# A two-layer graph network on one core: filler rows, sort layout, weight loads and first sums rearranged

### Which function is being tuned?

```python
# x (6250, 256), src, dst, edge_type_16 (100000,), Wf, Wb (16, 256, 256)
def typed_pass(feat, W, bias, src, dst, etypes, norm, n):
    proj = einsum('ni,rio->rno', feat, W)
    m = (proj[etypes, src] + bias) * norm[:, None]
    return segment_sum(m, dst, n)
h = relu(layernorm(x))
s = h @ loop_weight
x = x + 2 * s + self_bias + typed_pass(h, Wf, bf, src, dst, ...) + typed_pass(h, Wb, bb, dst, src, ...)
h = relu(layernorm(x))
g = (h @ W1).reshape(N, 8, 32)
e = leaky_relu((g * att_src).sum(-1)[src] + (g * att_dst).sum(-1)[dst], 0.2)
e = exp(e - segment_max(e, dst, N)[dst])
alpha = e / segment_sum(e, dst, N)[dst]
x = x + segment_sum(alpha[:, :, None] * g[src], dst, N) + b1
```

### What was edited?

- A filler place p, t asks for row 700 p + t of the table instead of the last row (in the attention for that number divided by 16).
- The sort keeps ten bits of a key's place in the free axis in both layouts, of which the middle ones are common to both: levels 1 to 10 run before the first turn, and each sort has 15 turns. There is at most one turn in a block.
- The loads of the small weights are issued after block 1's stores, no longer ahead of block 0's.
- In stage two the first 16 tiles are summed before the loop and ahead of the wait for the backward weights; the products of a block go with the sums of the next 16 tiles.
- The last division inverts 6 blocks first, and its groups are cut another way.

```diff
-    TURNS = 2 * (LOGN - 7) + 1
+    FREE = LOGN - 7
+    TURNS = 2 * (LOGN - FREE) + 1
...
-        self.hist = [(0, 3), (6, 13)]
-        self.first = [(3, 6), (26, 29)]
+        self.hist = [(0, 4), (6, 13)]
+        self.first = [4, 24]
         self.segments = 30
+        self.low = [{4: (1, 5), 5: (5, 7), 6: (7, 8), 7: (8, 9), 8: (9, 10), 9: (10, 11)},
+                    {25: (1, 5), 26: (5, 7), 27: (7, 8), 28: (8, 9), 29: (9, 10), 30: (10, 11)}]
-        for b in list(range(5, 5 + self.TURNS)):
-            self.turns_at[0][b] = 1
-        for b in range(29, 48):
-            self.turns_at[1][b] = 2 if b in (29, 32) else 1
+        for s in range(2):
+            b0 = max(self.low[s])
+            for b in range(b0, b0 + self.TURNS):
+                self.turns_at[s][b] = 1
+        self.in_b = {k: 3 for k in range(self.FREE + 1, LOGN + 1)}
+        self.in_b.update({LOGN - 2: 2, LOGN - 1: 2, LOGN: 1})
...
-            sp.dma_start(wl[:, :, :], ...)                # and the eight other small loads
+            def load_weights():
+                sp.dma_start(wl[:, :, :], ...)
...
                 table_rows(0, b)
+                if b == 1:
+                    load_weights()
...
+            for s in range(2):
+                pool.iota(sidx[s][:, 0:T], pattern=[[-1, T]], base=LOW, channel_multiplier=-APART).then_inc(spread_ready, 1)
...
+            sum_tiles(0, 0, False)
             for g in range(GR):
                 pe.wait_ge(w_in[g], 32)
             pe.wait_ge(rel_copied, 8 * NB)
-            with pe.Fori(0, NB) as it:
+            with pe.Fori(1, NB + 1) as it:
                 sum_tiles(0, it, True)
-            with pe.Fori(NB, IT2) as it:
+            with pe.Fori(NB + 1, IT2) as it:
                 sum_tiles(0, it, False)
...
                 if i and i % 2 == 0:
-                    for j in range(6, -1, -1):
+                    for j in range(9 - plan.in_b[k], -1, -1):
                         step(j)
                 elif i:
...
+                    for j in range(plan.in_b[k]):
+                        step(9 - j)
...
-                link(V.tensor_scalar(sidx[s][:, 0:T], tmp, float(N * R - 1), None, ALU.min), wait=False)
+                link(V.scalar_tensor_tensor(index, tmp, float(N * R - 1), index, ALU.is_gt, ALU.mult))
+                link(V.tensor_tensor(index, tmp, index, ALU.subtract), wait=False)
...
+            invert(0, 6, True)
...
+                if b0 == 0:
+                    invert(DVE_BLOCKS, NB, False)
+                    dve.sem_inc(den_ready, 1)
+                    invert(6, DVE_BLOCKS, True)
```

More of the change, by code:

```diff
@@ L53 @@
 class SortPlan:
-    TURNS = 2 * (LOGN - 7) + 1
+    FREE = LOGN - 7
+    TURNS = 2 * (LOGN - FREE) + 1
     def __init__(self, nb):
         self.nb = nb
-        self.hist = [(0, 3), (6, 13)]
-        self.first = [(3, 6), (26, 29)]
+        self.hist = [(0, 4), (6, 13)]
+        self.first = [4, 24]
         self.segments = 30
+        self.low = [{4: (1, 5), 5: (5, 7), 6: (7, 8), 7: (8, 9), 8: (9, 10), 9: (10, 11)},
+                    {25: (1, 5), 26: (5, 7), 27: (7, 8), 28: (8, 9), 29: (9, 10), 30: (10, 11)}]
         self.turns_at = [[0] * nb for _ in range(2)]
-        for b in list(range(5, 5 + self.TURNS)):
-            self.turns_at[0][b] = 1
-        for b in range(29, 48):
-            self.turns_at[1][b] = 2 if b in (29, 32) else 1
[L73 to L76, removed]
+        for s in range(2):
[4 more added lines that the diff above has]
+        self.in_b.update({LOGN - 2: 2, LOGN - 1: 2, LOGN: 1})
+        steps = [self.FREE * (self.FREE + 1) // 2]
+        for k in range(self.FREE + 1, LOGN + 1):
+            steps += [k - self.FREE + self.in_b[k], self.FREE - self.in_b[k]]
         self.given, self.taken = [], []
@@ L127, in build @@
     HALVES = T // HALF
+    APART = 700
+    assert APART * (P - 1) + T <= N * R
     DA = D + 1
@@ L142, in build @@
     DVE_BLOCKS = NB - 15
-    DVE_GROUPS = [(b, min(OB, DVE_BLOCKS - b)) for b in range(0, DVE_BLOCKS, OB)]
-    POOL_GROUPS = [(b, min(4, NB - 1 - b)) for b in range(DVE_BLOCKS, NB - 1, 4)] + [(NB - 1, 1)]
+    DVE_GROUPS = [(0, 2), (2, 4)] + [(b, min(OB, DVE_BLOCKS - b)) for b in range(6, DVE_BLOCKS, OB)]
+    POOL_GROUPS = [(DVE_BLOCKS, 2)] + [(b, min(4, NB - 1 - b)) for b in range(DVE_BLOCKS + 2, NB - 1, 4)] + [(NB - 1, 1)]
     GR = R // 2
@@ L323, in build @@
         sorted_out = sem("sorted_out")
+        spread_ready = sem("spread_ready")
         hT_in = sem("hT_in")
@@ L427, in _ @@
             load_x(2)
[L428 to L435, removed]
+            def load_weights():
+                sp.dma_start(wl[:, :, :], wloop.rearrange("(c i) o -> i c o", i=P)).then_inc(w_all, 16)
+                for c in range(2):
+                    sp.dma_start(w1x[:, c, 0:DH].rearrange("p (h f) -> p h f", f=F1)[:, :, 0:F_HEAD],
+                                 w1[c * P:(c + 1) * P, :].rearrange("i (h f) -> i h f", h=H)).then_inc(w_all, 16)
+                for j, b in enumerate((bself, bf, bb, b1)):
+                    sp.dma_start(bias_rows[:, j, :], b.partition_broadcast(P)).then_inc(w_all, 16)
+                for j, b in enumerate((att_src, att_dst)):
+                    sp.dma_start(att_rows[:, j, :], b.rearrange("h f -> (h f)").partition_broadcast(P)).then_inc(w_all, 16)
             def table_rows(s, it):
@@ L650, in _ @@
                         features(b + 1)
-                    if g == 2 and (len(turns) == 2 or b in plan.soon):
+                    if g == 7 and turns:
                         take_turn(*turns[0])
-                    if g == 7 and turns and b not in plan.soon:
-                        take_turn(*turns[-1])
                     if h0 <= b < h1 and g < per and (b - h0) * per + g < NB:
@@ L689, in _ @@
                 forward_one_hots(g)
-                if g % 2 == 0 and g // 2 < NB:
-                    features_again(g // 2)
+                if g % 2 == 0 and 0 < g // 2 <= NB:
+                    features_again(g // 2 - 1)
                 if g >= HALVES - 2:
@@ L861, in _ @@
                             turn_features(b + 1)
-                    if g == 2 and (len(turns) == 2 or b in plan.soon):
+                    if g == 7 and turns:
                         turn(*turns[0])
-                    if g == 7 and turns and b not in plan.soon:
-                        turn(*turns[-1])
                     if g == 5 and 0 < b - plan.segments <= NSEG:
@@ L893, in sum_tiles @@
                     if nodes and k == 0 and u == 1:
-                        pe.wait_ge(hT_again, it + 2)
+                        pe.wait_ge(hT_again, it + 1)
                     if nodes and k == 0 and u % 2:
-                        relations(it, u // 2)
+                        relations(it - 1, u // 2)
                     if nodes and k and u == 7:
                         own_rows(it)
+            sum_tiles(0, 0, False)
             for g in range(GR):
@@ L1111, in low_levels @@
                 for k in range(first, end):
-                    if k == 7:
+                    if k == plan.FREE:
                         v = keys[home[0]]
                         link(V.tensor_scalar(v, v, turn_sign[:, 0:1], None, ALU.mult))
-                        opening(6)
+                        opening(k - 1)
                     elif k > 1:
@@ L1126, in piece @@
                     home[0] = plan.taken[i - 1]
+                k = plan.FREE + (i + 1) // 2
                 if i and i % 2 == 0:
-                    for j in range(6, -1, -1):
+                    for j in range(9 - plan.in_b[k], -1, -1):
                         step(j)
                 elif i:
-                    k = 8 + i // 2
+                    at = k - 1 - plan.FREE
                     if k < LOGN:
-                        opening_by_turns(k - 8)
+                        opening_by_turns(at)
                     else:
-                        opening(k - 8)
-                    for j in range(k - 9, -1, -1):
+                        opening(at)
+                    for j in range(at - 1, -1, -1):
                         step(j)
+                    for j in range(plan.in_b[k]):
+                        step(9 - j)
                 assert home[0] == plan.given[i], (s, i)
@@ L1142, in unpack @@
                 dve.wait_ge(turn_back, 2 * (s + 1) * TURNS)
-                key = keys_i[plan.taken[-1]][:, 0:T]
+                dve.wait_ge(spread_ready, 2)
+                key = keys_i[plan.taken[-1]].rearrange("p (m h) -> p h m", h=P)[:, 0:T // 8, :]
                 tmp = keys_i[plan.given[-1]][:, 0:T]
-                link(V.tensor_scalar(tmp, key, LOW, None, ALU.bitwise_and))
-                link(V.tensor_scalar(sidx[s][:, 0:T], tmp, float(N * R - 1), None, ALU.min), wait=False)
+                part = tmp.rearrange("p (h m) -> p h m", m=8)
+                link(V.tensor_scalar(part, key, LOW, None, ALU.bitwise_and))
+                index = sidx[s][:, 0:T]
```

(29 more changed lines are left out.)

### What did one profiled run look like?

One profiled execution on the slowest core, in us unless ns is written; L12 is line 12 of the kernel. 1 busy time (PEld: TensorE's weight loads), 2 busy tenths in 40 slices (PEclk: granted clock), 3 DMA queues, 4 the chain that ended last, 5 costly groups with the idle time before them and its releaser, 6 DMA issues. The chain is left out here.

```text
span 4137.3 us, 49230 instructions
## 1 busy us (share of the span) xinstructions
PE 3466.3 (84%) x11150; PEld 2028.7 (49%) x11150; DVE 2497.2 (60%) x5624; ACT 1804.5 (44%) x4081; POOL 2417.9 (58%) x2558
## 2 busy tenths in 40 slices
PE   6999999799999999986777787777757777777774
PEld 2444444455555555543333343333445555555553
DVE  9557767455555555544444444443747787787787
ACT  2754343333333333343333333334346665555663
POOL 1000000277777777777777777777277777777773
PEclk9999999899999999987777767776778898787887
DMA  5444333566666666664333333334354444444456
GB/s 183 162 159 157 145 152 151 188 209 209 209 209 209 209 209 209 209 160 114 112 111 111 112 111 112 111 111 103 73 162 138 139 140 138 139 139 138 138 137 117
DMA packets 251791, 625.41 MB, mean 151 GB/s; under 512 B 55909, under 2 KB 114553, under 8 KB 251634
## 3 DMA queue, kind: packets, MB, share of 16 engines
q0 software_dynamic: 119808, 330.72, 30.0%
q1 hardware_dynamic: 131826, 292.95, 19.3%
HBM read 395.40 MB, written 228.06 MB: 151 GB/s over the span
## 5 line engine op out<-in xcount | busy, mean ns | idle before, releaser
L560 POOL DMA_INDIRECT arena<-table,sidx x1664 | 1576.3, 947 | 1317.6 <-DMA table<-wreg 769.7
L892 PE MATMUL bank<-arena 128*128 128x257 f32 x3328 | 1191.7, 473 | 282.2 <-DMA arena<-table,sidx 208.3
L892 PEld LDWEIGHTS bank<-arena 128*128 128x128 f32 x3328 | 663.5, 222 | 899.5 <-issue 509.9
L876 PE MATMUL bank<-wreg,hT 128*128 128x512 f32 x1568 | 740.3, 594 | 0.0
L826 PE MATMUL bank<-wreg,hT 128*128 128x512 f32 x1568 | 697.3, 598 | 15.9 <-ACT wreg L614 14.8
L1307 DVE TENSOR_TENSOR wreg<-wreg,bank 128x257 f32 x832 | 351.9, 423 | 594.2 <-PE bank L892 494.0
L1307 DVE TENSOR_TENSOR arena<-arena,bank 128x257 f32 x832 | 350.0, 421 | 361.5 <-PE bank L892 196.0
L1443 DVE TENSOR_TENSOR arena<-arena,bank 128x264 f32 x832 | 355.1, 427 | 199.3 <-PE bank L983 184.8
L826 PEld LDWEIGHTS bank<-wreg,hT 128*128 128x128 f32 x1568 | 293.0, 192 | 349.2 <-issue 346.6
L614 ACT COPY wreg<-bank 128x512 f32<-128x512 f32 x392 | 229.7, 586 | 413.7 <-PE bank L826 392.3
L876 PEld LDWEIGHTS bank<-wreg,hT 128*128 128x128 f32 x1568 | 294.5, 190 | 214.8 <-issue 196.4
(11 more groups left out here) (198 smaller groups left out, 3513.5 us busy)
## 6 DMA issues: line engine op xcount, KB each, us to landing
table<-wreg SPq DMA_DIRECT2D x392, 512.0 KB, 2.9
arena<-table,sidx POOLq DMA_INDIRECT x1664, 2.8
wreg<-locd SPq DMA_DIRECT2D x52, 512.0 KB
xin<-hTd SPq DMA_DIRECT2D x98, 128.0 KB, 2.5
gtab<-arena SPq DMA_DIRECT2D x49, 132.0 KB, 1.7
hTd<-hT SPq DMA_DIRECT2D x49, 128.0 KB, 2.6
wreg<-segd SPq DMA_DIRECT2D x52, 96.5 KB
arena<-gtab,sidx POOLq DMA_INDIRECT x288, 2.8
```

Of the source, the lines that this page charges most:

```text
L560: pool.indirect_dma_start(rows[:, t % 16, 0:D], None, table[s], bass.IndirectOffsetOnAxis(sidx[s][:, t:t + 1], 0)).then_inc(gathered[t % 1 ...
L876: mm = nc.tensor.matmul(bank[g % 2][:, :], hT[:, 0, c, :], wrel[:, 2 * g:2 * g + 2, c, :], start=(c == 0), stop=(c == 1))
L892: nc.tensor.matmul(bank[4 + u % 4][:, 0:DA], oh[:, u, :], rows[:, u, 0:DA], start=True, stop=True).then_inc(agg_done, 1)
```

### What were the times without the change?

| what | value |
|---|---|
| time, median of 3 runs | 4139.34 us (4136.81 to 4139.8) |
| profiled execution: its time, its span | 4139.12 us, 4137.3 us |
| granted TensorE clock, mean over the span | 0.869 |
| busy: PE, DVE, ACT, POOL | 3466.3, 2497.2, 1804.5, 2417.9 us |
| 100 to 400 us (stage one): PE busy | 300 of 300 us |
| 400 to 500 us (stage one, both sorts): PE busy | 91.06 of 100 us |
| 800 to 1700 us (stage two): PE busy | 900 of 900 us |
| 1820 to 2800 us (stage three): PE, POOL busy | 750.02, 737.45 of 980 us |
| 3040 to 4000 us (attention): PE, DVE, POOL busy | 728.10, 753.40, 727.84 of 960 us |

### What did the forecast say?

It took stages one and two as bound by TensorE, stage three and the attention by GpSimd's gathers, one in 1.25 us. Gains of 12, 12, 8, 12, 11, 3, 7 and 0 sum to 65 us: 4074 us, between 4054 and 4098.

### Faster or slower?

New time over old: 0.9831, so faster.

The changed kernel takes 4064.93 us (median of four runs, 4061.95 to 4074.38), the kernel before 4138.08 us beside it: a ratio of 0.9831, 95% interval 0.982 to 0.9843, or 73 us less. The profiled execution has a span of 4062.7 us against 4137.3 us, 74.6 us less, with a mean granted clock of 0.88 (0.869 before).

A forecast was written before the change was run, and what follows sets the result against it.

The forecast's parts named there:

- The start: Start of stage one: with small loads moved, TensorE's 14.79 us gap all but closes; 12 us gained.
- The turns: Stage one's sort: twelve fewer turns give 12 us, no more blocks with two turns 8 us.
- The seam of stages one and two: TensorE's 20.71 us wait for backward weights: summing 16 tiles there gains 12 us.
- The rival: Stage one: VectorE 4 us late to each of 30 turns, adding 120 us, near 4194 us; chance of slower 0.03.
- Fillers in stages two and three: Last tiles of both stages: the lag of filler gathers goes, 11 us in stage three, 3 us in stage two.
- Fillers in the attention: End of the attention: a gather landing after 15.48 us speeds up, VectorE partly busy meanwhile; 7 us gained.
- The last division: Final division after the attention: it keeps its work, so 0 us.

### Why was the prediction right, and where its terms were off?

**The main cause.** The 73 us have two causes of about equal size, each shown by undoing it alone in the changed kernel. The new sort takes twelve turns and the waits for VectorE off TensorE, which is busy nearly all of stage one: with the sort of before put back the kernel took 4096.13 us, 31.2 us more. Fillers with rows of their own let the gathers at the ends of the stages land at the pace of their issue: with fillers asking for one common row again it took 4094.53 us, 29.6 us more. A third, summing 16 tiles ahead of the products, is worth 9.9 us (4074.82 us without it). The start gives 5.4 us by the two traces; no run undid it alone. These make 76 us where 73 were measured: they overlap, as the old sort's 31.2 us include some 5 us in which its counting ate the start's gain, and each is a difference of medians that is good to a few us.

**The time: right.** 4074 us was forecast, between 4054 and 4098, and 4064.93 measured. The gain is 8 us larger than the 65 us of the sum, and that small miss is made of larger ones that partly cancel; that the total lies so near is in part luck. In the traces 29.0 us went by the end of stage one, 31.5 us in stages two and three, and 14.6 us in the attention and the last division, and the short node stage lost 0.4.

**The start: mis-sized, 5.4 us for 12.** The step was that moving the small loads out of the first stores' way all but closes the 14.79 us gap of block 0. It shrank to 5.34 us, and this rest is not the small loads': with them moved on to block 6 it is 5.13 us. And issued behind block 1's stores, from 56.57 to 63.4 us, the loads hold block 2's stores: ScalarE waits 7.41 us for a free stage buffer, which holds products until they are stored, and TensorE 5.24 us, and its next 16 products take 10.16 us where 16 take 7.03 elsewhere. The prediction priced the loads' old place and put the new one at nothing. With the loads issued behind block 6's stores the kernel took 4066.48 us, no less: the gap came again behind them, 5.45 us. By the Trainium skill, "DMA: Bandwidth & Descriptors", section "Issuing engines are not separate DMA queues", DMAs started by the scalar, sync or gpsimd engine all run on the same 16 DMA engines, and starting them from several engines at once saves only the time that a sequencer takes to start them. Issuing these loads from another engine was not run here.

**The turns: right in kind, 23.6 us for 20.** The step was that twelve turns fewer give 12 us and the end of blocks with two turns 8 us. Between block 4 and the end of stage one 23.6 us went. The turns' waits for VectorE fell from 11.8 us to none; 8.78 and 2.82 us of them had stood ahead of the first turn in the two blocks with two turns. Twelve turns of 1.06 us account for the rest. The rival, that longer pieces of the sort make VectorE late at each turn, did not come about: the idle time ahead of the transposes is 0.0 in the first 700 us, which hold all 30 turns.

**The seam of stages one and two: close, 9.9 us for 12.** The step was that 16 tiles summed in the wait for the backward weights make the loop start some 7 us later and take 20 us of gathers off the end of stage two. The loop's first product comes 29.9 us after the end of stage one, before the change 22.6 us: 7.3 us later. With the products of block 0 put back beside the first sums the kernel took 9.9 us more; in its trace stage three began 12.2 us later.

**Fillers in stages two and three: right, 17 us for 14.** The step was that the last tiles of a stage hold nothing but fillers, whose gathers lag, and that the lag goes: 11 us in stage three and 3 in stage two. With one row for all, the last tiles of stage three come 1.66 us apart (24 steps from 2880.77 to 2920.71 us before the change), though issued every 1.25 us, and those of stage two as slowly. They delay the first sum of stage three by 12 us (with the common row put back, 1840.32 us against 1828.08), the gather ring fills, and GpSimd stands (5.47 us at one place before the change). That costs 5.5 us in the issue of the last gather, where 3 was forecast, and the tail behind the last gather shrinks from 15.0 to 3.6 us, 11.4 us, where 11 was forecast. The whole 12 us of delay does not survive: stage three runs at GpSimd's pace, and what counts is how long GpSimd stood, with the common row put back 1.27, 2.79 and 5.15 us.

**Fillers in the attention: mis-sized, 11 us for 7 when undone, and 4 between the two traces.** The forecast took 7 us out of the 15.48 us in which one of the last gathers landed. With the common row put back the last two of the 52 batches waited 7.04 and 7.49 us for their rows, and of the 29.5 us of span 10.6 came after batch 49 had begun (18.9 us there). In the kernel before they waited 2.29 and 5.28 us, and the time from batch 49 to batch 51, 46.9 us, fell to 42.8. A reading that fits, though no run isolates it, is that long batches further ahead had given GpSimd a longer lead in the kernel before and so hid a part of the lag: there the last gather was issued 31.3 us after batch 49 began, and 35.8 us after it with the common row put back.

**The last division:** none forecast; from its first instruction to the end it takes 35.7 us instead of 37.1.

**What stays open: 10 us of the attention.** The 52 batches are numbered from 0 to 51. From batch 0 to batch 49 the kernel before took 993.0 us, the changed one 983.4. In the kernel before six of 51 intervals between batches are over 24 us, five of them ahead of batch 49; in the changed one none is, and with the common row put back only the last two are. A long batch and its neighbour before (windows of the kernel before: length, busy us of PE, PEld, DVE, ACT, POOL, granted clock, DMA share, GB/s):

```profile
3580.80:3599.88 19.08, 15.45 (x73) 11.63 (x72) 15.90 (x41) 12.34 (x26) 14.51 (x16) 0.82 0.49 140
3599.88:3625.99 26.11, 20.72 (x74) 16.60 (x73) 16.00 (x40) 12.46 (x26) 19.71 (x22) 0.64 0.47 133
```

Much the same work is done at a granted clock of 0.64 instead of 0.82. In the long batch a group of 16 look-up matmuls took 3.42 us where it takes 1.85 in others, as at the lower of the two levels, 1.2 GHz, and VectorE waited 9.6 us for TensorE instead of 2.6. With the common row, the old order of the first sums, or the old sort put back alone, the stretch from batch 0 to batch 49 took 985.5, 982.5 and 984.5 us, with no such batch. So none of the three alone brings the long batches back; whether they do so together, or whether it was only how the clock's falls met the batches in the one execution of the kernel before that was traced, is not settled.

### What carries over to other kernels?

Give the padding of a gather different addresses: as it collects in the last tiles, one common row drew out a stage's tail and, through the buffers' release, held up the next stage's start (29.6 us here). Price a moved transfer at its new place in the queue as well as at its old one. Where a stage is bound by one engine, instructions taken off it counted in full (twelve turns, 12.7 us), and work that needs nothing new can go into the wait for the next stage's data (9.9 us).

### What did the runs show of the hardware that was not expected?

- Gathers whose 128 requests all name one common row keep the DMA engines busy for longer with the same data: at the end of stage three 0.86 busy at 77 GB/s, against 0.36 at 105 GB/s with rows of their own; they then come 1.66 us apart instead of 1.25. 128 different rows near each other, the same for every gather, cost nothing (4062.42 us). One row per gather, another for the next, was as slow in the table of 1,024-byte rows at steps of 16 KiB and not slow in the table of 1,056-byte rows at steps of one row (4080.07 us in all), so one row per gather is not slow everywhere; what makes the difference between the tables is open.
- The clock fell while TensorE waited for rows. In the kernel before, the late tiles at the end of stage three, each waited for, began at 0.70 us for a pair of matmuls, as at 2.4 GHz, with waits of 0.46 to 1.24 us between them; from 2880.77 us on a pair took 1.22 us, and the granted clock was 0.50, its lower level of 1.2 GHz. The Trainium skill, "TensorE: Matmul & The Clock Gate", Part 1, says that recent activity releases the throttle; the trace agrees with that 0.50. It set no time there, as the rows came 1.66 us apart.
